# Cross-feature layers: bursts of four layer 2 groups, and the passes with high parts taken first

**Profiler page.** The page is one execution under the profiler, slowest core; times in us unless marked ns, Lnnn a source line. Parts: engine busy times, 40 slices in busy tenths (PEclk is TensorE's granted clock), DMA queues, the critical chain, the costliest instruction groups (busy, mean ns, idle before and its releaser), DMA issues.

```text
span 1703.9 us, 19520 instructions
## 1 busy us (share of the span) xinstructions
PE 1670.7 (98%) x7272; PEld 856.5 (50%) x7272; DVE 1588.8 (93%) x464; ACT 1048.9 (62%) x1113; POOL 1479.6 (87%) x631
## 2 busy tenths in 40 slices
PE   6799999999999999999999999999999999999998
PEld 2455455555555555555555555555455455545552
DVE  5899999999999999999999999999999999999987
ACT  2566656666666666566666566666666665666652
POOL 0499899899999989998998989899999899989994
PEclk9999999999999999999999999999999999999999
DMA  9755576665676655666555766566766567666523
GB/s 226 182 136 138 143 176 154 155 145 140 148 186 148 148 142 142 165 168 154 141 140 143 182 152 160 136 145 153 180 148 145 135 147 175 159 152 146 137 66 87
DMA packets 77824, 256.71 MB, mean 151 GB/s; under 512 B 14496, under 2 KB 15648, under 8 KB 77600
## 3 DMA queue, kind: packets, MB, share of 16 engines
q1 hardware_dynamic: 76864, 252.24, 61.6%
q10 hardware_dynamic: 864, 3.21, 0.7%
HBM read 137.43 MB, written 0.52 MB: 81 GB/s over the span
## 4 chain that ended last, share of the span: by engine, by line
PE 93%; DVE 2%; DMA 1%; issue 1%; ACT 1%; POOL 1%; SPq 1%; ACTq 0%; DVEq 0%
PE z L447 51%; PE z L434 39%; PE z L404 2%; PE z L417 1%; DVE pairs L357 1%; DVE pairs L345 1%; DMA x_coarse<-xT 1%; POOL low L287 1%; ACT high L528 0%; DVE low L374 0%; DMA x_fine<-xT 0%; SPq L250 0%; ACT relus L547 0%; POOL pairs L298 0%; ACT h_base L539 0%
## 5 line engine op out<-in xcount | busy, mean ns | idle before, releaser
L287 POOL TENSOR_TENSOR low<-pairs,high 128x1024 fp32r<-128x1024 f32 x492 | 1166.8, 2394 | 198.6 <-ACT high L528 198.0
L357 DVE TENSOR_TENSOR pairs<-x_fine,coarse_ps 128x3072 f32<-128x3072 f32 (+1 forms) x256 | 988.1, 3862 | 60.7 <-PE z L447 58.3
L447 PE MATMUL z<-pairs,w 128*64 128x512 f32 x4096 | 906.3, 595 | 0.8 <-ACT relus L555 0.8
L528 ACT ACTIVATE high<-pairs 128x1024 fp32r<-128x1024 f32 x496 | 510.5, 1048 | 326.0 <-DVE pairs L345 322.8
L345 DVE TENSOR_TENSOR pairs<-x_fine,coarse_ps 128x4096 f32<-128x4096 f32 x127 | 561.1, 4418 | 18.7 <-ACT coarse_ps L508 13.3
L447 PEld LDWEIGHTS z<-pairs,w 128*64 128x64 f32 x4096 | 283.1, 137 | 559.0 <-issue 553.5
L434 PE MATMUL z<-high,w_hi 128*128 128x512 f32 x992 | 401.6, 405 | 7.1 <-POOL low L287 5.0
L434 PE MATMUL z<-high,w_lo 128*128 128x512 f32 x992 | 388.2, 391 | 0.0
L434 PE MATMUL z<-low,w_hi 128*128 128x512 f32 x992 | 386.5, 390 | 0.0
L298 POOL TENSOR_TENSOR pairs<-x_fine,h_coarse 128x1024 f32<-128x1024 f32 x125 | 301.5, 2412 | 2.1 <-PE z L447 2.1
L434 PEld LDWEIGHTS z<-high,w_hi 128*128 128x128 f32 x992 | 186.5, 188 | 141.2 <-issue 98.2
(11 more groups left out here) (23 smaller groups left out, 119.2 us busy)
## 6 DMA issues: line engine op xcount, KB each, us to landing
h_coarse<-h_base SPq DMA_DIRECT2D x434, 256.0 KB, 3.7
x_coarse<-xT SPq DMA_DIRECT2D x256, 256.0 KB, 4.8
x_fine<-xT SPq DMA_DIRECT2D x128, 256.0 KB, 4.5
x_fine<-xT SPq DMA_DIRECT2D x64, 512.0 KB, 7.0
pairs<-h_base SPq DMA_DIRECT2D x14, 256.0 KB, 5.1
pairs<-w1t ACTq DMA_DIRECT2D x4, 512.0 KB, 10.0
w<-w2t ACTq DMA_DIRECT2D x1, 1024.0 KB, 5.1
y<-y_sb SPq DMA_DIRECT2D x8, 64.0 KB
```

What stands on the lines that cost most here:

```text
L287: nc.gpsimd.tensor_tensor(low1[:, q % PAIRS1, a], pairs1[:, q % PAIRS1, a], high1[:, t % HIGHS].bitcast(fp32), ALU.subtract).then_inc(lo_m ...
L357: nc.vector.tensor_tensor(pairs2[:, g % PAIRS2, 0:n], x_fine[:, c % FINE, 0:n], spread(s, n), ALU.mult).then_inc(pairs_made, 1)
L447: mm = nc.tensor.matmul(z2[F * h:F * h + F, :], w2[:, NA * b + a, :], pairs2[:, g % PAIRS2, a, h * HALF:(h + 1) * HALF], start=(b == 0 and ...
L528: nc.scalar.activation(high1[:, t % HIGHS], pairs1[:, q % PAIRS1, a], ACT.Copy).then_inc(hi_made, 1)
```

**Timings so far.**

| | before |
|---|---|
| profiled execution | 1705.72 us, span 1703.9 us |
| TensorE matmul busy | 1670.7 us (98%) |
| VectorE busy | 1588.8 us (93%), 464 instructions |
| GpSimd busy | 1479.6 us (87%), 631 instructions |
| ScalarE busy | 1048.9 us (62%) |
| layer 1 product, VectorE L345 | 127 of 4418 ns |
| rest of a tile, GpSimd L287 | 492 of 2394 ns |
| layer 2 tile, GpSimd L298 | 125 of 2412 ns |
| 0 to 60 us | TensorE busy 37.55 us |
| 60 to 112 us | TensorE busy 47.60 us |
| 800 to 851.8 us (one chunk) | TensorE 51.80, VectorE 49.23, GpSimd 46.58, ScalarE 33.00 us |
| last 53 us | TensorE busy 46.84 us |

**Task.**

```python
def _cin_layer(x0, hidden, W, b, n_fields, h_prev):
    Wr = W.reshape(W.shape[0], n_fields, h_prev)
    z = jnp.einsum('ofh,bef,beh->boe', Wr, x0, hidden) + b[:, None]
    return jax.nn.relu(z)
x0 = jnp.transpose(x, (0, 2, 1))
z1 = _cin_layer(x0, x0, W1, b1, F, F)            # W1: 128 x 4096
direct1, nxt = (z1[:, :H1, :], z1[:, H1:, :])    # H1 = 64
hidden1 = jnp.transpose(nxt, (0, 2, 1))
z2 = _cin_layer(x0, hidden1, W2, b2, F, H1)      # W2: 64 x 4096
return jnp.sum(jnp.concatenate([direct1, z2], axis=1), axis=-1)
```

**Change tried.** TensorE takes two layer 1 groups and then four layer 2 groups (k counts these rounds). Within a layer 1 group it takes the passes with high tiles of all four tiles first and then the four low tiles. The orders of products, copies, rests and loads on the other engines follow. High tiles have six buffers, the first six layer 1 groups are whole fp32, z2 has two halves in turn, one relus buffer replaces two, and in the first microseconds the second coarse tile is made on TensorE from fine rows and not loaded. SyncE issues the weight loads in between those of x. Unchanged are the number of layer 2 matmuls and of passes per layer 1 group that isn't whole. The core of the diff:

```diff
-LAST_Q = (NG - 1 + LAG) // 2
+LAST_K = (NG - 1 + LAG) // 4
...
-HIGHS = 4
+HIGHS = 6
...
+WHOLE = 6
+FIRST_K = 4
+def burst2(k):
+    return [g for g in range(4 * k - LAG, 4 * k - LAG + 4) if 0 <= g < NG]
+def part2(k, j):
+    return [g for g in burst2(k) if (g + LAG) % 4 == j]
+def vector_order():
+    for q in range(WHOLE):
+        yield 1, q
+    yield 2, 0
+    yield 1, WHOLE
+    yield 2, 1
+    yield 1, WHOLE + 1
+    for j in range(3):
+        for g in part2(FIRST_K - 1, j):
+            yield 2, g
+    for k in range(FIRST_K, LAST_K + 2):
+        if 2 * k < NQ:
+            yield 1, 2 * k
+            yield 1, 2 * k + 1
+        for g in part2(k - 1, 3):
+            yield 2, g
+        for j in range(3):
+            for g in part2(k, j):
+                yield 2, g
+ORDER = {product: s for s, product in enumerate(vector_order())}
 def seq1(q):
-    return q + min(max(first_g(q), 0), NG)
+    return ORDER[1, q]
 def seq2(g):
-    return min((g + LAG) // 2 + 1, NQ) + g
+    return ORDER[2, g]
...
+        z_out = z2[:, (GRP - 1) % 2, 0:2 * P].rearrange("p (k o) -> p k o", k=2)
...
+            load_coarse(0)
+            load_first(0)
+            load_w1(0)
+            load_first(1)
+            load_first(2)
+            load_first(3)
+            load_w1(1)
+            load_w1(2)
             load_coarse(2)
-            for q in range(LAST_Q + 1):
-                if q < 2:
-                    load_fine(1, 2 * q, 2)
-                elif q == 4:
-                    load_fine(2, 0, 2)
-                elif q in (5, 6):
-                    load_fine(2, q - 3, 1)
-                rotate_hidden(first_g(q))
-                rotate_hidden(first_g(q) - 1)
-                if q == NQ:
+            load_w1(3)
...
             def rest(q, a):
-                t = q * NA + a
-                if a >= pool_rests(q):
-                    return
-                pool.wait_ge(hi_made, t - WHOLE * NA + 1)
+                t = (q - WHOLE) * NA + a
+                pool.wait_ge(hi_made, t + 1)
                 nc.gpsimd.tensor_tensor(low1[:, q % PAIRS1, a], pairs1[:, q % PAIRS1, a],
                                         high1[:, t % HIGHS].bitcast(fp32), ALU.subtract).then_inc(lo_made, 1)
...
+            for k in range(FIRST_K - 1, LAST_K + 2):
+                for a in range(NA + 1):
+                    if a == 2:
+                        for g in part2(k - 1, 3):
+                            help2(g)
+                    if a < NA and 2 * k < NQ:
+                        rest(2 * k, a)
+                if 2 * k < NQ:
                     for a in range(NA):
-                        rest(q, a)
-                for g in groups_of(q):
-                    help2(g)
+                        rest(2 * k + 1, a)
+                for j in range(3):
+                    for g in part2(k, j):
+                        help2(g)
...
+            for a in range(NA):
+                dve.wait_ge(first_fine[a], 32)
+                if a == 0:
+                    dve.wait_ge(copied, 1)
+                tile1(0, a)
+                if a == 0:
+                    dve.wait_ge(shifted, 1)
+                if a == NA - 1:
+                    sum_weights(1)
+                tile1(1, a)
+                if a == 0:
+                    sum_weights(0)
...
+            def shift_rows():
+                pe.wait_ge(shift_made, 1)
+                pe.wait_ge(first_fine[0], 32)
+                for h in range(2):
+                    mm = nc.tensor.matmul(coarse_ps[:, 1, h * HALF:(h + 1) * HALF], shift16,
+                                          x_fine[0:F, 0, 0, h * HALF:(h + 1) * HALF], start=True, stop=True)
+                mm.then_inc(shifted, 1)
...
             def group1(q):
                 k = q % L1G
-                if q < WHOLE + L1G:
-                    pe.wait_ge(w1_lo_made, k + 1)
+                if q == WHOLE:
+                    pe.wait_ge(w1_lo_made, L1G)
                 for a in range(NA):
-                    t = q * NA + a
-                    if a >= pool_rests(q):
-                        pe.wait_ge(early_lo_made, early_before(q) + a - pool_rests(q) + 1)
-                    else:
-                        pe.wait_ge(lo_made, lows(q, a))
-                    high, low = high1[:, t % HIGHS], low1[:, q % PAIRS1, a]
+                    t = (q - WHOLE) * NA + a
+                    pe.wait_ge(hi_made, t + 1)
                     for h in range(2):
-                        for w, p in ((w1_hi, high), (w1_lo, high), (w1_hi, low)):
-                            mm = nc.tensor.matmul(z1[:, h, :], w[:, k * NA + a, :], p[:, h * HALF:(h + 1) * HALF],
-                                                  start=False, stop=(k == L1G - 1 and a == NA - 1 and p is low))
+                        for w in (w1_hi, w1_lo):
+                            mm = nc.tensor.matmul(z1[:, h, :], w[:, k * NA + a, :],
+                                                  high1[:, t % HIGHS, h * HALF:(h + 1) * HALF],
+                                                  start=False, stop=False)
+                    mm.then_inc(highs_used, 1)
+                for a in range(NA):
+                    t = (q - WHOLE) * NA + a
+                    pe.wait_ge(lo_made, t + 1)
+                    for h in range(2):
+                        mm = nc.tensor.matmul(z1[:, h, :], w1_hi[:, k * NA + a, :],
+                                              low1[:, q % PAIRS1, a, h * HALF:(h + 1) * HALF],
+                                              start=False, stop=(k == L1G - 1 and a == NA - 1))
                     mm.then_inc(tiles1_used, 1)
...
+            shift_rows()
             pe.wait_ge(small_loaded, 16)
-            for q in range(LAST_Q + 1):
-                if q < NQ:
-                    if q % L1G == 0:
-                        squares1(q // L1G)
-                    if q < WHOLE:
-                        whole1(q)
-                    else:
-                        group1(q)
-                if q == 5:
+            pe.wait_ge(ident_made, 1)
+            for k in range(LAST_K + 1):
+                if 2 * k < NQ:
+                    if k % 2 == 0:
+                        squares1(k // 2)
+                    for q in range(2 * k, 2 * k + 2):
+                        if q < WHOLE:
+                            whole1(q)
+                        else:
+                            group1(q)
+                if k % (2 * GRP) == 3 and k > 3:
+                    turn(k // (2 * GRP) - 1)
+                if k == 2:
                     pe.wait_ge(w2_loaded, 16)
-                    pe.wait_ge(ident_made, 1)
-                for g in groups_of(q):
+                for g in burst2(k):
                     group2(g)
...
             def round_high(q, a):
-                t = q * NA + a
+                t = (q - WHOLE) * NA + a
                 act.wait_ge(pairs_made, seq1(q) + 1)
-                if q > WHOLE:
-                    act.wait_ge(tiles1_used, t - HIGHS + 1)
+                if t >= HIGHS:
+                    act.wait_ge(lo_made, t - HIGHS + 1)
+                    act.wait_ge(highs_used, t - HIGHS + 1)
...
+            for k in range(FIRST_K, LAST_K + 2):
+                u, v = 2 * k, 2 * k + 1
+                if k % (2 * GRP) == 5 and k > 5:
+                    copy_out(k // (2 * GRP) - 1)
+                if u < NQ:
+                    round_high(u, 0)
+                for g in part2(k - 1, 3):
+                    copy2(g)
+                if u < NQ:
+                    round_high(u, 1)
+                if k % 2 == 0 and u < NQ:
+                    square(k // 2)
+                if u < NQ:
+                    round_high(u, 2)
+                if u < NQ:
+                    round_high(u, 3)
+                for g in part2(k, 0):
+                    copy2(g)
+                if k % 2 == 0 and u <= NQ:
+                    read_direct(k // 2 - 1)
+                if k % 2 == 0 and u <= NQ:
+                    read_hidden(k // 2 - 1)
+                if k % 2 == 1 and k >= 5:
+                    read_z2((k - 5) // 2)
+                if u < NQ:
+                    round_high(v, 0)
+                for g in part2(k, 1):
+                    copy2(g)
+                if u < NQ:
+                    round_high(v, 1)
+                for g in part2(k, 2):
+                    copy2(g)
+                if u < NQ:
+                    round_high(v, 2)
+                copy1(u + 2)
+                if u < NQ:
+                    round_high(v, 3)
+                copy1(v + 2)
```

More of the change, by code:

```diff
@@ L105, in cin_program @@
         small_sb = sb("small_sb", [P, O1 + 2])
-        relus = sb("relus", [P, 2, HALF])
-        sums = sb("sums", [P, 2, NCH, NB])
+        relus = sb("relus", [P, HALF])
+        sums1 = sb("sums1", [P, 2 * GRP, NB])
+        sums2 = sb("sums2", [P, GRP, NB])
         ident = sb("ident", [P, P])
@@ L159, in fine_count, with products2, z1_of, xc_count @@
             return 96 * (c // FINE) + (0, 64, 96)[c % FINE]
-        def early_before(q):
```

(197 more changed lines are left out.)

152 lines of the change are left out of this document (47 added, 105 removed).

**After the run.** The edit saved 2.3% of the run time.

| | before | after |
|---|---|---|
| median | 1705.87 us (4 runs, 1705.49 to 1706.9) | 1667.48 us (4 runs, 1667.33 to 1667.65) |
| ratio | | 0.9774, 95% interval 0.9757 to 0.9791 |
| profiled span | 1703.9 us | 1665.7 us |
| TensorE idle in the span (span less busy) | 33.2 us | 16.6 us |
| VectorE busy | 1588.8 us | 1574.2 us (95%) |

What follows compares the result with a forecast made beforehand. The prediction took TensorE to bound the kernel: 1706 us, less 21 for switches, plus 2 for waits, less 9 at the start, gives 1678 us, range 1662 to 1697.

Steps and rivals of the forecast that it cites:

- term for the start: First microseconds of the kernel: 12 us less TensorE idle, two more whole groups cost 3 us, net 9 us less.
- TensorE bounds the kernel, before and after: Middle of the kernel: TensorE never idles, a chunk takes it 51.80 us against VectorE's 49.23 and GpSimd's 46.58.
- Half of the switches go, 61 of 0.35 us, 21 us: TensorE's rounds: about 61 switch pairs between layer 1 and layer 2 passes go, 0.35 us each, 21 us less.
- VectorE and GpSimd just fit, with 2 us of waits: Each round: VectorE some 24.9 us, GpSimd 24.0, against TensorE's about 25.5; 2 us added for TensorE's waits.
- The fear that three buffers and a shared relus buffer would starve a burst of four groups: Layer 2 bursts: ScalarE chained to TensorE, 0.9 us wait in each of 62 rounds, 56 us, about 1732 us; slower 0.09.
- High parts first gives GpSimd 3.6 us more: Layer 1 groups: high-first order gives GpSimd 3.6 us (16 passes) more before its first rest is needed.
- 1.7 us from the last chunk: End of the kernel: the prediction took it to stay as it was, with no term in the sum.

**Why the prediction was right, and why its term for the start was too small.**

The main cause: the kernel went from 1705.87 to 1667.48 us, and 22.1 of the 38.4 us came in the steady part because TensorE switches half as often between the fp32r passes of layer 1 and the fp32 passes of layer 2, 58 times fewer at 0.38 us for one switch each way. With the same matmuls and four passes of the next layer 1 group put inside layer 2's burst, 30 such switches more cost 10.6 us, and 60 more cost 22.4 us. Another 14.4 us came in the first 94 us, where TensorE idled 11.3 us instead of 26.9, and 1.7 us in the last chunk.

- **TensorE bounds the kernel, before and after.** Right. In the steady part the chain of waits holds TensorE alone in both kernels, and over 29 chunks it was idle for 0.24 us before and not at all after.
- **Half of the switches go, 61 of 0.35 us, 21 us.** Right in mechanism and size: 22.1 us in 29 chunks of two switches each, 0.38 us for one, and about 1 us more in the last chunk. The prediction found 0.43 us for one and put 0.08 us down to scatter. That was so: the group that it read took 5.74 us, and the others take 5.66. One switch splits into 0.22 us for the first fp32r passes behind fp32 ones and 0.16 us for the way into layer 2's passes. In the trace before, the first weight load behind a burst starts with its matmul, at 847.21 us, while later ones start one pass, 0.23 us, ahead:

```profile
847.21 0.19 PEld L434 LDWEIGHTS z<-high,w_hi 128*128 128x128 f32 x1 [0.81 <-issue]
```

So the return reads as a weight load (0.19 us) that has nothing to hide behind. That reading was not tried by itself. The Trainium skill, TensorEngine Tiling (Array Packing), Key Properties, says that a change of the tiling mode drains the array. Layer 2's passes are 128x64 pieces side by side and layer 1's are 128x128, so the trace agrees that such a change has a price, 0.37 us for both ways. It also shows that the data type need not change for it. In the kernel after, the fifth and sixth layer 1 groups are fp32 passes of 128x128, between a chunk's squares (the four fp32 matmuls that begin its layer 1 sum, 64x128) and layer 2's pieces (fp32, 128x64); TensorE's weight loads there:

```profile
44.38 0.30 PEld L553 LDWEIGHTS z<-pairs 128*128 128x128 f32 x2 [0.76 <-issue]
44.91 0.19 PEld L553 LDWEIGHTS z<-pairs 128*128 128x128 f32 x1 [0.24 <-issue]
45.34 0.19 PEld L553 LDWEIGHTS z<-pairs 128*128 128x128 f32 x1 [0.24 <-issue]
...
58.31 0.20 PEld L597 LDWEIGHTS z<-pairs,w 128*64 128x64 f32 x4 [0.76 <-issue]
58.79 0.14 PEld L597 LDWEIGHTS z<-pairs,w 128*64 128x64 f32 x2 [0.28 <-issue]
```

Their 32 instructions take 13.93 us (44.38 to 58.31), where 32 steps of 0.429 us are 13.73: 0.10 us is lost behind the squares (0.53 us to the next load and not 0.43) and 0.10 us before layer 2's pieces, whose second pair then comes 0.48 and not 0.43 us behind the first. The way into layer 2's pieces thus costs 0.15 us from fp32 passes too, as much as from fp32r ones. No stretch of these runs changes the data type at one tile, so what the type adds by itself, if anything, is open.

- **VectorE and GpSimd just fit, with 2 us of waits.** The fit was right, the 2 us were not needed: between 400 and 1200 us no matmul waits for GpSimd, and VectorE still waits for TensorE before its layer 1 products (54.7 us in all). The fear that three buffers and a shared relus buffer would starve a burst of four groups, 0.9 us in each round and 1732 us, did not come true.
- **High parts first gives GpSimd 3.6 us more.** True and worth nothing in the steady part: with the passes of each tile together again a chunk took 51.04 us, as long as with high parts first, and the kernel 1668.88 us. The reason is in the trace after: GpSimd's last rest of a round ends at 842.24 us and its pass starts only at about 845.3. At the start the order may spare TensorE some 1.4 us (the difference of the medians).
- **The start saves 9 us: 12 us less idle, 3 us more work.** This term was mis-sized; it measured 14.4 us. The idle time fell by 15.6 us (26.9 to 11.3), and the busy time grew by 1.25 and not 3 us. The two whole groups did cost 2.7 us more (14.00 against 2 x 5.66 us). The matmuls that make the second coarse tile, which the sum left out, brought the busy time of the first 13.9 us from 2.0 to 5.45 us, but they filled a wait: the first group starts at 13.9 us in both kernels. What the sum missed is the clock. Before, the granted clock was 0.59 of full from 27 to 31 us, behind TensorE's wait of 4.3 us at 22.8 us, and its weight loads stood 0.85 us apart (29.23 to 30.08 us), which is the pace of 1.2 GHz, and then 0.43 us, that of 2.4 GHz. From 57 to 62 us, behind waits of 3.8 and 2.4 us, it was 0.52. By the distances between starts these slow passes cost some 4 us (an estimate: 22.80 us for 48 instructions where 48 steps of 0.429 us are 20.6, and about 2 us behind 57 us), and after there are none of them. Waits that end also give back the slow passes behind them. The Trainium skill, TensorE: Matmul & The Clock Gate, What's actually happening, ties the clock to how busy the array was lately; the trace agrees, with a mean of 0.93 over the first 60 us before, with 22 us idle, and 1.00 after, with 8.5. In both kernels the first loads, up to 17 us, stood 0.85 us apart as well, though the granted clock reads 1.00 there, so the difference between the two begins behind the wait at 22.8 us.
- **Which part of the start.** By the two traces the fourth group ends 6.5 us sooner (49.92 to 43.40 us), and 7.9 us came behind it. With the loads and the first four groups in the order of before, and all else as after, the kernel took 1674.67 us, 7.2 us more; 5.8 us of these stood already at the end of the fourth group. Of the 7.9 us behind it, 7.8 are TensorE's waits, which fell from 10.6 to 2.8 us. There the first chunk's layer 1 lies in z2's banks, so that the squares of the next need not wait for the reads (3.8 us before), and two more whole groups put GpSimd's first rests off. No run took these two apart, so this half of the start is read from the traces and not shown by a run.

The sum, 1678 us, was 10.5 us too high: 5.4 us of it from the start, 2 us from waits that did not come, about 1 us from the switches of the 29 chunks, and 1.7 us from the last chunk, where the 0.8 us wait for the read of z2 had been taken as unchanged and the rest is switches again. What is left is rounding and the difference between profiled executions and medians.

**What to carry to other kernels.**

An engine that shows no idle time can still pay between two kinds of work: compare the time of a group right behind the other kind with that of a group behind its own kind (here 5.66 and 5.44 us), do so for both ways, multiply by the count of switches, and check that the buffers and the next engine (here VectorE with 25.0 of 25.5 us in a round) carry the longer bursts. At a start, count the slow passes behind each wait with the wait. An experiment that adds switches must keep everything that overlaps: splitting the two halves of the squares, which ran side by side, and putting them between layer 1 groups cost 1.04 us a chunk where the two returns to fp32r cost 0.48 us.

**What was not expected of the hardware.**

Two fp32 matmuls on separate halves of the rows (the squares that begin a chunk's layer 1 sum) take 1.06 us together, and one of them alone takes 1.05 us, so the pair is the unit to move. Moving it from the end of layer 2's burst to between two layer 1 groups added only 0.24 us for each chunk and not 0.37 (the kernel took 1675.08 us); the pair takes 1.06 us in both places, so its own entry seems to be paid in both.

fp32r passes of 512 columns stand 0.227 us apart for as long as they go on, in every kernel here. The Trainium skill, TensorE: Matmul & The Clock Gate, Back-to-back issue gap, gives N / 2.4 + 2.5 ns for a matmul by itself, which is 216 ns for 512 columns, and about 131 ns for a sustained stream of weight loads and matmuls of that width. Here each pass has its own weight load and 227 ns were measured, so neither figure holds for these passes, and the measurement stands. With 24 passes in a group the difference from 216 ns is 0.26 us, more than a return to fp32r costs, and no run here looked for its cause.
